# A decoder layer on eight cores: products with the near keys' distances, two normalisations and the loads placed anew

**Profiler page.** How to read it: one execution, slowest core, us unless ns; L and a number is a source line. 1 busy time by engine, 2 the same in 40 slices (tenths; PEclk the granted TensorE clock), 3 DMA queues, 4 the chain that set the end, 5 groups by cost and what they waited for, 6 DMA issues and landing times. The chain is left out here.

```text
span 168.7 us, 4608 instructions; the slowest of 8 cores (153.7 to 168.7 us)
## 1 busy us (share of the span) xinstructions
PE 140.5 (83%) x1658; PEld 103.9 (62%) x1658; DVE 117.0 (69%) x452; ACT 72.6 (43%) x182; POOL 82.5 (49%) x111
## 2 busy tenths in 40 slices
PE   6926999999982998999999969089995699999930
PEld 2614788777841666778767657067773586777720
DVE  1030559677944698777595697956799878999892
ACT  3160566697521236834687447323344333300100
POOL 8300369688707029790439979900419235132221
PEclk9995699999999699999999999957999789999997
DMA  7899413659985000022602441000000000000000
GB/s 127 242 260 284 116 26 69 198 155 202 177 211 165 3 4 2 4 41 64 243 2 73 120 114 43 0 4 0 4 2 0 4 0 4 27 0 27 2 27 27
DMA packets 6051, 12.95 MB, mean 77 GB/s; under 512 B 1143, under 2 KB 3687, under 8 KB 6030
## 3 DMA queue, kind: packets, MB, share of 16 engines
q1 hardware_dynamic: 5742, 12.21, 28.9%
q10 hardware_dynamic: 288, 0.46, 0.9%
HBM read 10.67 MB, written 0.46 MB: 66 GB/s over the span
## 5 line engine op out<-in xcount | busy, mean ns | idle before, releaser
L957 DVE CUSTOM_DVE_ANT_0 lowered_x<-bank,alibi_sb 112x375 f32<-112x375 f32 x64 | 32.0, 543 | 10.8 <-PE bank L551 7.9
L788 ACT ACTIVATE probsT_x<-bank 128x336 f32<-128x336 f32 x64 | 23.8, 455 | 14.0 <-PE bank L573 13.7
L1181 POOL TENSOR_TENSOR probsT_x<-probsT_x,near_sb 119x448 f32<-119x448 f32 x16 | 18.2, 1138 | 14.1 <-ACT probsT_x L788 14.0
L1154 POOL TENSOR_TENSOR probs_s<-probs_s,nmax_s 112x448 f32<-112x448 f32 x16 | 14.7, 935 | 16.9 <-DVE nmax_s L890 16.9
L890 DVE CUSTOM_DVE_ANT_0 probs_s<-bank,causal_sb 112x112 f32<-112x112 f32 x64 | 13.0, 270 | 10.4 <-PE bank L467 10.4
L1137 POOL TENSOR_TENSOR rstd<-veps,minus_half 112x1 f32<-112x1 f32 x12 | 6.6, 551 | 26.7 <-DVE veps L920 26.7
L573 PE MATMUL bank<-q_strips,k_strips 32*128 32x112 f32 x384 | 15.4, 291 | 0.8 <-DMA k_strips<-k_x 0.3
L573 PEld LDWEIGHTS bank<-q_strips,k_strips 32*128 32x128 f32 x384 | 12.8, 191 | 4.7 <-issue 3.4
L925 DVE TENSOR_SCALAR x<-y,mv,rstd 112x256 f32<-112x256 f32 x8 | 11.4, 1428 | 3.9 <-POOL rstd L1137 3.8
L404 PE MATMUL bank<-xwkv,ctxT 128*128 128x256 f32 (+1 forms) x48 | 13.7, 410 | 0.5 <-DVE lows L957 0.5
L411 PE MATMUL bank<-wexp_hi,x2T_lo 128*112 128x512 f32 x32 | 13.5, 422 | 0.0
(11 more groups left out here) (123 smaller groups left out, 308.9 us busy)
## 6 DMA issues: line engine op xcount, KB each, us to landing
alibi_sb<-in_alibi_dram SPq DMA_DIRECT2D x4, 656.2 KB, 11.2
w_stage<-in_w_staged_dram SPq DMA_DIRECT2D x4, 512.0 KB, 4.2
ctxT<-in_ctx_turned_dram SPq DMA_DIRECT2D x4, 375.0 KB, 10.6
...
```

The lines of the kernel that those rows point to most:

```text
L788: nc.scalar.activation(probsT_x[quad % 3][:, :, r * T:(r + 1) * T], held["st", b, j, r][:, 0:NC * T].rearrange("p (c t) -> p c t", t=T), A ...
L957: nc.vector.tensor_tensor_reduce(out=lowered_x[n % 3][:], in0=held["sx", b, j, r][0:T, 0:KEYS], in1=alibi_sb[:, STRIPS * j + r, :], scale= ...
L1154: nc.gpsimd.tensor_tensor(lowered, lowered, least, ALU.subtract).then_inc(s["lowered_s_sb"], 1)
L1181: nc.gpsimd.tensor_tensor(probs, probs, near_sb[:, STRIPS * j:STRIPS * (j + 1), :] .rearrange("p h t -> p (h t)"), ALU.mult).then_inc(s["n ...
```

**Old kernel.**

| what | value |
| --- | --- |
| median of 3 runs (lowest, highest) | 172.62 us (171.68, 173.19) |
| the profiled execution: its own time / its span on the slowest core | 170.66 us / 168.7 us |
| spans of the 8 cores | 153.7 to 168.7 us |
| TensorE busy (core 7, as all below) | 140.5 us, 83% of the span |
| VectorE busy | 117.0 us, 69% |
| ScalarE busy | 72.6 us, 43% |
| GpSimd busy | 82.5 us, 49% |
| GpSimd, products with the near keys' factors, x16 | 18.2 us, mean 1138 ns |
| VectorE, rows' maxima of the cross scores, x64 | 32.0 us, mean 543 ns |

**Reference program.**

```python
x = layernorm(x + self_attention(x))     # q = xWq+bq; latent = gelu(xWkd+bkd), its halves added;
                                         # k, v = latent Wku+bku; causal softmax; Wo+bo
x = layernorm(x + cross_attention(x, ctx))
x = layernorm(x + experts(x))            # 8 experts of 256x256, softmax router, best two weighted
# cross_attention: softmax(q k^T / 4 - slope[h] * |key - query - 263|) v, then Wo+bo
# layernorm(x): (x - mean) / sqrt(var + 1e-5)
```

**Patch.**

`near_cross` moves from GpSimd to VectorE. The last step of the first two layernorms moves from VectorE to ScalarE, as `Identity(y * rstd + below)`, where GpSimd makes `below = -mean * rstd` in an instruction of its own. The third layernorm's stays on VectorE. The second pair of turned `x` is issued by the sync engine as its fourth load, where ScalarE issued it once the columns had landed; the slopes are its eighth load, ahead of the second context, where they were the nineteenth; the steps go back from fourth to thirteenth, and the wait for the first turned `x` is gone from the list. On ScalarE `strips_filled` stood first and now stands behind the first values. All five lists and the 225 or so entries of `BANKS` are new.

```diff
+        below = [sb(f"below{n}", [T, 1]) for n in range(2)]
...
+            def load_xT(p):
+                sp.dma_start(xT[p][:], x_turned[p]).then_inc(xT_loaded[p], 16)
...
-                (load_causal,), (load_columns,), (load_queries,), (load_steps,), (load_x, 0), (load_keys,), (load_kv,),
-                (load_ctx, 0), (after, "xT"), (load_bias_rows,), (load_cross,), (load_x, 1), (load_alibi, 0),
...
+                (load_columns,), (load_queries,), (load_keys,), (load_xT, 1), (load_kv,), (load_causal,),
+                (load_ctx, 0), (load_slopes,), (load_ctx, 1), (load_x, 0), (load_bias_rows,), (load_cross,),
+                (load_steps,), (load_x, 1), (load_alibi, 0), (load_outs,), (load_x, 2), (load_x, 3), (load_alibi, 1),
...
@@ scalar
-            awaited(act, "columns")
-            act.dma_start(xT[1][:], x_turned[1]).then_inc(xT_loaded[1], 16)
...
+            def layernorm(n, dst, y, b):
+
+                act.wait_ge(s[f"below{n}"], b + 1)
+                return nc.scalar.activation(dst[:], y[:], ACT.Identity, bias=below[n - 1][:, 0:1],
+                                            scale=rstd[n - 1][:, 0:1])
+
+            def norm_self(b):
+                since(act, s["x1T_mm"], b)
+                since(act, s["x1b_sb"], b)
+                layernorm(1, x1, y1, b).then_inc(s["x1_sb"], 1)
+
+            def norm_cross(b):
+                since(act, s["x2T_mm"], b)
+                since(act, s["moe_acc"], (b - 2) * EXPERTS + 1)
+                layernorm(2, x2[b % 2], y2, b).then_inc(s["x2_sb"], 1)
...
-                (strips_filled, 0), (latent, 0), (keys_self, 0), (values_self, 0), (latent, 1), (exps_self, 0, 0),
...
+                (latent, 0), (keys_self, 0), (latent, 1), (values_self, 0), (exps_self, 0, 0), (keys_cross, 0, 0),
...
@@ vector
-            def layernorm(n, dst, y, b):
-                dve.wait_ge(s[f"rstd{n}"], b + 1)
-                return nc.vector.tensor_scalar(dst[:], y[:], mv[n - 1][:, 0:1], rstd[n - 1][:, 0:1],
-                                               ALU.subtract, ALU.mult)
...
+            def near_cross(b, j):
+                quad = b * QUADS + j
+                if quad == 0:
+                    awaited(dve, "near")
+                dve.wait_ge(s["probs_x_sb"], (quad + 1) * STRIPS)
+                probs = probsT_x[quad % 3][0:NEAR, NC - 1, :]
+                nc.vector.tensor_tensor(probs, probs, near_sb[:, STRIPS * j:STRIPS * (j + 1), :]
+                                        .rearrange("p h t -> p (h t)"), ALU.mult).then_inc(s["near_x_sb"], 1)
...
@@ gpsimd
+            def mean_below(n, b):
+
+                pool.wait_ge(s[f"rstd{n}"], b + 1)
+                nc.gpsimd.tensor_scalar(below[n - 1][:], mv[n - 1][:, 0:1], rstd[n - 1][:, 0:1], -1.0, ALU.mult,
+                                        ALU.mult).then_inc(s[f"below{n}"], 1)
...
             def norm_self(b):
                 inverse_deviation(1, b)
+                mean_below(1, b)
...
             def norm_cross(b):
                 inverse_deviation(2, b)
+                mean_below(2, b)
...
-            def near_cross(b, j):
...
```

More of the change, by code:

```diff
@@ L44 @@
 BANKS = {
[L45 to L54, removed]
[35 rows of a table removed]
@@ L90 @@
[L90 to L91 removed]
+    ("atr_s", 0): 6, ("atr_s", 1): 6, ("atr_s", 2): 3, ("atr_s", 3): 7, ("atr_x", 0): 6, ("atr_x", 1): 5,
+    ("atr_x", 2): 1, ("atr_x", 3): 6, ("ks", 0): 7, ("ks", 1): 4, ("kx", 0, 0): 6, ("kx", 0, 1): 7,
+    ("kx", 1, 0): 4, ("kx", 1, 1): 6, ("kx", 2, 0): 5, ("kx", 2, 1): 6, ("kx", 3, 0): 3, ("kx", 3, 1): 7,
@@ new lines @@
+    ("lat", 0): 4, ("lat", 1): 6, ("logits", 0): 2, ("logits", 1): 0, ("logits", 2): 1, ("logits", 3): 3,
+    ("lows", 0, 0): 3, ("lows", 0, 1): 6, ("lows", 1, 0): 3, ("lows", 1, 1): 2, ("lows", 2, 0): 1,
+    ("lows", 2, 1): 1, ("lows", 3, 0): 6, ("lows", 3, 1): 0, ("moe", 0, 0): 3, ("moe", 0, 1): 3, ("moe", 0, 2): 6,
+    ("moe", 0, 3): 5, ("moe", 1, 0): 3, ("moe", 1, 1): 4, ("moe", 1, 2): 2, ("moe", 1, 3): 7, ("moe", 2, 0): 6,
+    ("moe", 2, 1): 2, ("moe", 2, 2): 1, ("moe", 2, 3): 5, ("moe", 3, 0): 6, ("moe", 3, 1): 3, ("moe", 3, 2): 5,
@@ L92 @@
+    ("moe", 3, 3): 1, ("ot", 0): 4, ("ot", 1): 4, ("ot", 2): 5, ("ot", 3): 2, ("otr_s", 0): 1, ("otr_s", 1): 1,
+    ("otr_s", 2): 2, ("otr_s", 3): 6, ("otr_x", 0): 4, ("otr_x", 1): 7, ("otr_x", 2): 4, ("otr_x", 3): 5,
[35 rows of a table added]
+    ("wo_s", 2): 7, ("wo_s", 3): 1, ("wo_x", 0): 7, ("wo_x", 1): 0, ("wo_x", 2): 3, ("wo_x", 3): 1, ("x1T", 0): 2,
+    ("x1T", 1): 2, ("x1T", 2): 1, ("x1T", 3): 1, ("x2T", 0): 5, ("x2T", 1): 0, ("x2T", 2): 5, ("x2T", 3): 3,
 }
@@ L363, in _ @@
             for step, *at in (
-                (load_causal,), (load_columns,), (load_queries,), (load_steps,), (load_x, 0), (load_keys,), (load_kv,),
-                (load_ctx, 0), (after, "xT"), (load_bias_rows,), (load_cross,), (load_x, 1), (load_alibi, 0),
[L366 to L370, removed]
+                (load_columns,), (load_queries,), (load_keys,), (load_xT, 1), (load_kv,), (load_causal,),
+                (load_ctx, 0), (load_slopes,), (load_ctx, 1), (load_x, 0), (load_bias_rows,), (load_cross,),
+                (load_steps,), (load_x, 1), (load_alibi, 0), (load_outs,), (load_x, 2), (load_x, 3), (load_alibi, 1),
+                (spread_keys, 0), (load_alibi, 2), (load_ctx, 2), (load_alibi, 3), (load_near,), (spread_keys, 1),
+                (load_ctx, 3), (stage_weights, 0), (stage_weights, 1), (spread_keys, 2), (stage_weights, 2),
+                (spread_keys, 3), (stage_weights, 3), (store, 0), (store, 1), (store, 2), (store, 3),
             ):
@@ L634, in _ @@
             for step, *at in (
[L635 to L639, removed]
@@ L665, in _ @@
-                (experts_pair, 0, 2), (att_cross_turned, 2), (x2_turned, 1), (scores_turned, 3, 2), (out_cross, 2),
-                (router, 1), (weighted_cross, 3, 0), (scores_turned, 3, 3), (experts_pair, 0, 3), (x2_turned, 2),
+                (latent, 0), (queries_self, 0), (keys_self, 0), (values_self, 0), (latent, 1), (scores_self, 0),
+                (keys_self, 1), (keys_cross, 0, 0), (values_cross, 0, 0), (turned_self, 0, 0), (scores_self, 1),
+                (turned_self, 0, 1), (turned_self, 0, 2), (turned_self, 0, 3), (keys_cross, 0, 1), (weighted_self, 0),
@@ new lines, in _ @@
+                (values_cross, 0, 1), (out_self_turned, 0), (queries_self, 1), (values_self, 1), (att_self_turned, 0),
+                (turned_self, 1, 0), (values_cross, 0, 2), (out_self, 0), (turned_self, 1, 1), (turned_self, 1, 2),
+                (turned_self, 1, 3), (scores_self, 2), (weighted_self, 1), (values_cross, 1, 0), (keys_cross, 1, 0),
+                (x1_turned, 0), (turned_self, 2, 0), (out_self_turned, 1), (keys_cross, 1, 1), (queries_cross, 0),
+                (turned_self, 2, 1), (scores_self, 3), (att_self_turned, 1), (turned_self, 2, 2), (turned_self, 2, 3),
@@ new lines, in _ @@
+                (out_self, 1), (values_self, 2), (values_cross, 1, 1), (scores_cross, 0, 0), (weighted_self, 2),
+                (scores_cross, 0, 1), (values_cross, 1, 2), (out_self_turned, 2), (scores_cross, 0, 2),
+                (turned_self, 3, 0), (att_self_turned, 2), (x1_turned, 1), (keys_cross, 2, 0), (lows_turned, 0, 0),
+                (scores_cross, 0, 3), (turned_self, 3, 1), (values_self, 3), (turned_self, 3, 2), (queries_cross, 1),
+                (turned_self, 3, 3), (scores_turned, 0, 0), (lows_turned, 0, 1), (out_self, 2), (scores_turned, 0, 1),
@@ new lines, in _ @@
+                (scores_cross, 1, 0), (weighted_self, 3), (scores_cross, 1, 1), (scores_turned, 0, 2),
+                (weighted_cross, 0, 0), (scores_cross, 1, 2), (keys_cross, 2, 1), (scores_turned, 0, 3),
+                (lows_turned, 1, 0), (out_self_turned, 3), (weighted_cross, 0, 1), (scores_turned, 1, 0),
+                (weighted_cross, 0, 2), (weighted_cross, 0, 3), (scores_cross, 1, 3), (x1_turned, 2),
+                (out_cross_turned, 0), (att_self_turned, 3), (queries_cross, 2), (scores_turned, 1, 1), (out_self, 3),
@@ new lines, in _ @@
+                (att_cross_turned, 0), (lows_turned, 1, 1), (keys_cross, 3, 0), (scores_cross, 2, 0),
+                (scores_turned, 1, 2), (keys_cross, 3, 1), (scores_cross, 2, 1), (values_cross, 2, 0), (x1_turned, 3),
+                (scores_cross, 2, 2), (values_cross, 2, 1), (lows_turned, 2, 0), (weighted_cross, 1, 0),
+                (scores_turned, 1, 3), (weighted_cross, 1, 1), (scores_turned, 2, 0), (queries_cross, 3),
+                (scores_cross, 2, 3), (out_cross, 0), (weighted_cross, 1, 2), (weighted_cross, 1, 3),
@@ new lines, in _ @@
+                (scores_turned, 2, 1), (scores_cross, 3, 0), (lows_turned, 2, 1), (scores_cross, 3, 1),
+                (out_cross_turned, 1), (x2_turned, 0), (values_cross, 2, 2), (values_cross, 3, 0), (router, 0),
+                (scores_turned, 2, 2), (scores_cross, 3, 2), (experts_pair, 0, 0), (att_cross_turned, 1),
```

(101 more changed lines are left out.)

112 lines of the change are left out of this document (7 added, 105 removed), and 70 rows, old and new, of the table BANKS.

**Outcome.** Faster: a run takes 12.7% less time than it did.

| | before | after |
| --- | --- | --- |
| median of 10 runs | 172.17 us | 159.9 us |
| lowest, highest | 170.21, 173.68 us | 148.85, 160.7 us |
| ratio of the undisturbed runs | | 0.8727, 95% interval 0.8633 to 0.8821 |
| core read below: span, granted clock | core 7: 168.7 us, 0.934 | core 2: 143.4 us, 0.992 |
| TensorE busy / idle on it | 140.5 / 28.2 us | 130.1 / 13.3 us |

The time falls by 12.7%, from 172.2 to about 150 us.

What follows compares the result with a forecast made beforehand. TensorE, busy for 83% of the span, was taken to bound the kernel, with the gain in its gaps. 3 (start) + 3 (blocked norm) + 1 (other norms) - 1 (products) = 6 us off 172.6: 166.6 us, range 163.0 to 170.5.

Steps and rivals of the forecast that it cites:

- 3 for the start: At the kernel's start TensorE's waits for the latent and the second turned x go: 4.4 us at most, 3 counted.
- 3 + 1 for held norms: At the layernorms: 3 us from the blocked norm at 127.56 us (3.7 less the hop), 1 us from other blocked norms.
- less 1 for VectorE's products: A loss of 1 us, as the products moved to VectorE hold weighted values behind queued maxima.
- The clash: At 127.56 us GpSimd's subtraction and two products block VectorE's layernorm step, 4.55 us; about 8 us blocked over eight steps.
- TensorE's long gap: TensorE idles 3.73 us for the result of VectorE's blocked layernorm step at 127.56 us.
- VectorE's new load: VectorE gains 16 products, about 10 us, nearly the 11.4 us it loses, so its load stays level.
- The gap that queued products might open in the last third: In the last third, products behind VectorE's maxima and later loads could stall TensorE some 8 us: 174.5 us; slower 0.05.
- the two early waits: TensorE's waits at the start: 1.92 us for the latent behind the strips, 2.50 us for the second turned x.

**Why the prediction was right and wrong.**

**The measured outcome and its main cause.** The kernel went from 172.2 to about 150 us (ratio 0.8727). The main cause is the new order of all steps with its PSUM banks and loads, taken together, and not the moved work: with the new lists and the old assignment of work to engines undisturbed cores (granted clock over 0.87) took 149.6 us (median), where before has 165.2 and after 144.9. And with the new assignment and the old start in both, the step from the old to the new lists took the ratio from 0.967 to 0.882, 15 of the 22 us (11 us by the median core). Order, banks and later loads were not tried apart, so their shares stay open.

**Direction.** Faster was forecast, with a chance of 0.87, and it is faster. The size was wrong: 166.6 us was forecast, and both the undisturbed 150 us and the median of all runs, 159.9 us, lie below the range of 163.0 to 170.5.

**What bounds it: right.** TensorE bounds the kernel and the gain lies in its gaps. Between a core of before (168.7 us) and one of after (143.4 us) TensorE's idle time fell from 28.2 to 13.3 us.

**The step that failed: the sum counted only gaps that a moved piece of work explained, and took the lists as given.** "6 us off 172.6" (3 for the start, 3 + 1 for held norms, less 1 for VectorE's products) had nothing for the new lists. They brought 11 to 15 us. On the pair of cores read stretch by stretch, 9.1 us apart, 7.8 us were idle time of TensorE, and after 45 us no wait of the old lists was longer than 1.5 us, so none stands out in a list of waits. The profile of before did show how much idle time there was: 28.2 us of TensorE on one core, and 15 us between the fastest and the slowest core of the same program. The forecast counted on 7 us of it and never asked what the new order would do with the rest. Part of what the order does is to keep VectorE and GpSimd apart: with the old assignment the norms' steps and the index copies took 17.9 us in the old lists and 7.7 in the new ones, with the new assignment the products on VectorE 15.4 and 10.2 us.

**A second term was missing: the clock.** Each long gap was counted at its own length. The granted clock fell to its lower level (1.2 GHz) behind such gaps: in before, behind 4.49 us of idle time, it was 0.50 from 111 to 115 us and 1.00 again at 116. The 1658 matmuls took 140.5 us of busy time on the core of before and 130.1 on that of after, 10.4 us that no gap shows.

**The clash: found, but half of it, and its value mis-sized.** GpSimd held up VectorE's last step of a layernorm, and the forecast gave these norms 3 + 1 us less 1 for VectorE's new products, 3 us in all. (The 3.73 us that it read as TensorE's long gap are the weight load's; the matmul behind it idled 3.51.) With the new assignment alone in the old lists, well placed, the time fell by 3.3%, 5.7 us. A part that the forecast missed is the copy of two indices in the experts' router: 5.11 us for an instruction of 0.17 us, with TensorE idle 4.49 us behind it. The chain of waits doesn't show it, as it begins right behind that wait, at 110 us. How the 5.7 us divide between norms and copies was not measured. The whole assignment was not needed: in the new lists, with the products back on GpSimd and the norms on ScalarE, undisturbed cores took 144.5 us, as after's 144.9, and with the norms' step on VectorE too 149.6. There the norms' step is what had to leave VectorE. The Trainium skill states in "SBUF — State Buffer", section "Who interferes with whom", that VectorE and GpSimd share a port pair that one instruction holds for its whole length, and it names copies, tensor_scalar and instructions with two SBUF inputs against GpSimd's reads. By the traces all three forms stood (5.11, 4.55 and up to 4.68 us), and the hold of the copy went over four GpSimd instructions in a row.

**VectorE's new load: right, but by the lists.** About 10 us were forecast for the 16 products, and they take 10.2 (638 ns each); VectorE's busy time fell from 117.0 to 108.4 us. The gap that queued products might open in the last third didn't come. In the old lists the same products took 15.4 us, which the forecast had no term for.

**The start: its size about right, its reason not.** 3 us were counted for the two early waits. With before's start put into the new kernel the time was 151.2 us, so the start is worth about 2 us of it. But it isn't worth that by itself: in the old lists the same start made the first exponential 7 us earlier and left the undisturbed cores at 165.4 us, as before's 165.2. On one core there the late slopes held the first maximum of the cross scores at 47.4 us; with the slopes early as well the undisturbed cores stood at 165.6 us, and on one of them TensorE idled 4.8 us ahead of the first product with the context instead.
